# Loading the first weights of each recurrence step ahead of the wait for h

## The edit

A helper `multiply_loaded` builds a matmul that does not load weights but uses those already loaded. In each step the weights of the first matmul are loaded by an instruction of its own ahead of the wait for `h_ready`, and the first matmul, behind the wait, uses them. The other eight matmuls are as before and in the same order.

```diff
+            def multiply_loaded(into, weights, moving):
+
+                return pe.add_instruction(mybir.InstMatmult(
+                    name=nc.get_next_instruction_name(), engine=mybir.EngineType.PE, ins=[pe.lower_ap(moving), pe.lower_ap(weights)], outs=[pe.lower_ap(into)],
+                    start_tensor_calc=False, stop_tensor_calc=False, tile_size=(P, P), tile_position=(0, 0),
+                    bass_skip_group_check=True, ldweights=False))
+
...
                     def gate_sum(gate, summed):
                         into = bank(NGATE * k + gate)[:, col:col + 1]
-                        for part in range(1, -1, -1):
-                            nc.tensor.matmul(into, Vparts[:, gate, part, :], h_high[:, q, 0:1],
+                        if gate == 0:
+                            multiply_loaded(into, Vparts[:, 0, 1, :], h_high[:, q, 0:1])
+                        else:
+                            nc.tensor.matmul(into, Vparts[:, gate, 1, :], h_high[:, q, 0:1],
                                              start=False, stop=False, skip_group_check=True)
+                        nc.tensor.matmul(into, Vparts[:, gate, 0, :], h_high[:, q, 0:1],
+                                         start=False, stop=False, skip_group_check=True)
                         nc.tensor.matmul(into, Vlow[:, gate, :], h_low[:, q:q + 1],
                                          start=False, stop=True, skip_group_check=True).then_inc(summed, 1)
 
+                    nc.tensor.ldweights(Vparts[:, 0, 1, :])
                     pe.wait_ge(h_ready, t + 1)
                     gate_sum(0, i_summed)
```

## The program it belongs to

```python
def step(carry, xs):
    h, c = carry
    xi_t, xf_t, xg_t, xo_t = xs
    i_t = jax.nn.sigmoid(xi_t + h @ V_i)
    f_t = jax.nn.sigmoid(xf_t + h @ V_f)     # reaches no output
    g_t = jnp.tanh(xg_t + h @ V_c)
    o_t = jax.nn.sigmoid(xo_t + h @ V_o)
    c_new = h * c + i_t * g_t
    h_new = o_t * jnp.tanh(c_new)
    return ((h_new, c_new), h_new)
(_, _), hs = lax.scan(step, (h0, c0), (xi, xf, xg, xo))
...
x = x + _L1_ffn_ref(_layernorm(x, axis=-1)[None], ...)[0]
```

## Where the time went without the edit

| | before |
|---|---|
| median of 3 runs | 2867.71 us (2866.27 to 2871.64) |
| the profiled execution's own time | 2865.86 us |
| its span in the profile | 2864.1 us |
| busy PE / PEld | 2377.1 us (83%) / 1223.0 us (43%) |
| busy DVE / ACT | 1742.3 us (61%) / 1452.3 us (51%) |
| granted TensorE clock, mean | 0.99 |
| L469 matmuls (V's remainder and high part) | 12288, 166 ns mean |
| L469 loads | 12288, 96 ns mean |
| PEld idle ahead of L469's loads, until DVE's L939 | 1234.6 us |
| `keep_busy` matmuls (L440) | 6076, 350 ns mean |
| chain that ended last, by engine | ACT 42%, PE 30%, DVE 17%, issue 10% |

### Profiler output for the unedited kernel

How to read it: one execution, slowest core, us unless ns; L and a number is a source line. 1 busy time by engine, 2 the same in 40 slices (tenths; PEclk the granted TensorE clock), 3 DMA queues, 4 the chain that set the end, 5 groups by cost and what they waited for, 6 DMA issues and landing times.

```text
span 2864.1 us, 80371 instructions
## 1 busy us (share of the span) xinstructions
PE 2377.1 (83%) x27014; PEld 1223.0 (43%) x27014; DVE 1742.3 (61%) x13013; ACT 1452.3 (51%) x8454; POOL 31.3 (1%) x34
## 2 busy tenths in 40 slices
PE   4989878888888888888888888888888888888887
PEld 4764465434344443443334434344444443434443
DVE  6457787555555555555555555555555555555555
ACT  5432135555555555555555555555555555555554
POOL 0000031000000000000000000000000000000000
PEclk9999989999999999999999999999999999999999
DMA  7010000000000000000000000000000000000000
GB/s 259 1 38 0 0 1 7 2 2 2 2 2 2 2 2 2 2 2 2 2 2 2 2 2 2 2 2 2 2 2 2 2 2 2 2 2 2 2 2 16
DMA packets 12883, 27.68 MB, mean 10 GB/s; under 512 B 1972, under 2 KB 9655, under 8 KB 10423
## 3 DMA queue, kind: packets, MB, share of 16 engines
q1 hardware_dynamic: 10406, 22.02, 2.2%
q10 hardware_dynamic: 2064, 0.55, 0.1%
HBM read 21.52 MB, written 1.05 MB: 8 GB/s over the span
## 4 chain that ended last, share of the span: by engine, by line
ACT 42%; PE 30%; DVE 17%; issue 10%; DMA 1%; SPq 0%; DVEq 0%; ACTq 0%
ACT work L635 25%; PE psum L469 15%; DVE work L939 13%; ACT work L626 11%; ACT psum L628 5%; PE psum L384 4%; PE psum L471 3%; PE psum L328 3%; PE psum L440 2%; PE psum L341 1%; DVE work L860 1%; DMA work<-in_adj_dram 1%; DVE FT L898 1%; PE psum L448 1%; PE psum L364 1%
## 5 line engine op out<-in xcount | busy, mean ns | idle before, releaser
L440 PE MATMUL psum<-MASKT,identity_b 128*128 128x448 bf16 x6076 | 1477.5, 350 | 0.0
L469 PEld LDWEIGHTS psum<-work,MASK 128*128 128x128 f16 x12288 | 543.9, 96 | 1235.6 <-DVE work L939 1234.6
L469 PE MATMUL psum<-work,MASK 128*128 128x1 f16 x12288 | 722.1, 166 | 394.8 <-DVE work L939 392.1
L626 ACT ACTIVATE work<-psum 128x1 f32<-128x1 f32 x2048 | 350.8, 171 | 1102.5 <-PE psum L471 1102.5
L635 ACT ACTIVATE work<-psum,work 128x3 f32<-128x3 f32 x2048 | 726.5, 355 | 8.6 <-DVE work L947 5.7
L934 DVE TENSOR_TENSOR work<-work 128x2 f32<-128x2 f32 x2048 | 329.1, 161 | 572.6 <-ACT work L630 572.6
L471 PE MATMUL psum<-work,MASK 128*128 128x1 f16 x6144 | 642.8, 163 | 0.0
L939 DVE CUSTOM_DVE_ANT_0 work<-work 128x5 f16<-128x5 f32 x2048 | 344.3, 168 | 311.7 <-ACT work L635 26.2
L440 PEld LDWEIGHTS psum<-MASKT,identity_b 128*128 128x128 bf16 x6076 | 436.1, 95 | 183.4
L471 PEld LDWEIGHTS psum<-work,MASK 128*128 128x128 f16 x6144 | 505.1, 96 | 0.0
L944 DVE SCALAR_TENSOR_TENSOR work<-psum,work 128x1 f32<-128x1 f32 x2048 | 432.7, 211 | 3.7 <-issue 3.7
(11 more groups left out here) (135 smaller groups left out, 1030.3 us busy)
## 6 DMA issues: line engine op xcount, KB each, us to landing
work<-in_adj_dram SPq DMA_DIRECT2D x16, 1024.0 KB, 5.0
work<-in_L_ffn_Wd_dram SPq DMA_DIRECT2D x4, 512.0 KB, 6.2
out_dram<-work SPq DMA_DIRECT2D x4, 256.0 KB, 2.3
work<-in_L_ffn_bd_dram SPq DMA_DIRECT2D x1, 512.0 KB, 6.4
W<-in_L_ffn_W_dram ACTq DMA_DIRECT2D x1, 256.0 KB, 2.8
watt<-in_L_gnn_w_att_dram ACTq DMA_DIRECT2D x2, 64.0 KB, 5.6
work<-in_L_gnn_Wq_dram SPq DMA_DIRECT2D x1, 64.0 KB, 8.2
Wfc<-in_L_gnn_W_fc_dram ACTq DMA_DIRECT2D x1, 64.0 KB, 5.9
```

The costliest lines, as they stand in the source:

```text
L440: nc.tensor.matmul(bank(b)[:, HALF:CH], identity_b[:], MASKT[:, part % NGATE, 0:CH - HALF], start=False, stop=False, skip_group_check=True)
L469: nc.tensor.matmul(into, Vparts[:, gate, part, :], h_high[:, q, 0:1], start=False, stop=False, skip_group_check=True)
L626: nc.scalar.activation(sig_i[:, q], bank(NGATE * k)[:, col:col + 1], ACT.Sigmoid, scale=1.0 / SCALE_G).then_inc(i_ready, 1)
```

## Timing with the edit

Faster: a run takes 1.2% less time than it did.

| | before | after |
|---|---|---|
| median | 2866.99 us (2864.96 to 2871.64, 4 runs) | 2831.82 us (2826.82 to 2835.31, 4 runs) |
| ratio | | 0.9875, 95% interval 0.9861 to 0.989 |
| the profiled execution's own time / its span | 2865.86 / 2864.1 us | 2829.23 / 2827.5 us |
| busy PE / PEld | 2377.1 / 1223.0 us | 2346.5 / 1363.8 us |
| granted TensorE clock, mean | 0.99 | 0.99 |

The kernel is 35.2 us faster. The recurrence has 2048 steps, each waiting for the one before. Over 2048 steps that is 17.2 ns a step; the ends of the ratio's interval make it 15.4 to 19.5 ns. All other stages are untouched, and the granted clock is 1.00 in every stretch from 700 to 2700 us in both profiles, the upper of its two levels (2.4 GHz).

What follows compares the result with a forecast made beforehand. The prediction took a serial chain of 2048 recurrence steps of 1.15 us, some 2,360 of 2868 us, to bound the kernel. About 16 ns saved a step, 33 us in all, gave 2835 us, range 2812 to 2867.

Steps and rivals of the forecast that it cites:

- What is taken from TensorE's start is taken from the step: Recurrence step: TensorE idles until DVE ends h, the rest follows rigidly, so the whole gain, about 16 ns, shortens each step.
- Over the nine small matmuls to ACT and back: Chain within a recurrence step: from DVE, which ends h, over all nine small matmuls to ACT and back; step 1.15 us.
- The size: First matmul of each step: about 16 ns saved, between 10 and 24, from matmuls lasting 163 ns in median, 178 at most.
- Of such a pair the load is a part: Small matmuls of a step: load and matmul pairs take 25 ns each, and the load is a part of that.
- The feared other side: Wait between first matmul and its load releases later or stops later loads running ahead: about 2886 us; slower given 0.10.
- The range: Whole kernel: 2812 to 2867 us around 2835, from 10 to 24 ns a step; milder case leaves the time unchanged.

## Afterwards

### Why the prediction was right, and where two of its readings were not

The change loads the weights of each recurrence step's first matmul ahead of the wait for h, so that only the matmul waits. The forecast was 2835 us from a gain of 16 ns a step; measured were 2831.82 us, 17.2 ns a step.

**The main cause** is that this load no longer stands between the arrival of h and the first matmul. With the same load and the same bare matmul, but the load behind the wait, the kernel took 2870.6 us, the time of before (2869.8 us beside it; ratio 0.9998, 0.9985 to 1.001). With the weights loaded early and then loaded again behind the wait it took 2867.82 us (0.9995, 0.9984 to 1.0005). So neither the form of the instruction nor earlier work of TensorE gives the gain, to within some 5 us by these intervals. The empty place between wait and matmul gives it.

**What is taken from TensorE's start is taken from the step: held, but for 2 to 3 ns.** The forecast had TensorE idle until h comes and everything behind it follow rigidly. The median step in the trace shrank from 1155 to 1138 ns, and 17 ns times 2048 is 35 us, the measured difference. Of 20 ns saved up to ACT's first read, 2 to 3 came back between the long tanh and DVE.

**"Over the nine small matmuls to ACT and back": failed.** The chain of the step runs over six of them at most. In the profile after, the long tanh starts at 1501.66 us, before ACT has ended its read of the output gate (1501.72), and DVE's work on that gate ends 0.15 us before it starts to make h. The last three matmuls are off the chain. In the profile before it is the same (1502.04 against 1502.10). The sum didn't suffer: the first matmul stands at the head of the chain either way, and the forecast took nothing from the later eight.

**The size: held.** The load's record lasts 95 to 96 ns, but the forecast took 15 ns, from the longest matmuls of 178 ns among those of 163, and rounded it up to 16. In the kernel with the load back behind the wait, where the first matmul has a line of its own, all of these last 177 to 178 ns; with the load ahead they last 163 to 164. The starts say the same: from the first matmul to the second it was 39 ns and is 25. That is 14 ns. The forecast left the matmul's own start where it was; it came 6 ns sooner behind DVE's write of h (233 to 227 ns), and with what came back this makes 17. That the forecast's 16 lies so near is in part luck, as it had neither the 6 ns nor what came back. Whether the 14 ns are the first matmul's wait for its own load or a delay of the second pair stays open.

**"Of such a pair the load is a part": failed.** The forecast saw 25 ns from one load and matmul to the next and took the load as a share of it. With the second matmul's load left out too (it then used the first one's weights), the kernel took 2833.0 us, 0.987 of the time before, no less than with the change alone (2831.82 us, 0.9875), and the two matmuls without a load between them still started some 25 ns apart. So 25 ns are the distance of these two matmuls with a load between them or without, and the second load costs nothing. The seven loads behind it were not tried one by one; their matmuls keep the same 25 ns. The sum didn't suffer, since the 15 ns came from the durations and not from the pair. But whoever had priced the second load at 17 ns by this reading would have got nothing.

**The feared other side: did not come.** A wait that sits between a matmul and its load was to be released later, or to keep the next loads from running ahead, for about 2886 us. The release isn't later (0.04 us against 0.05). The next load does stay behind the wait, starting at 1501.15 us with the first matmul. That is free: the second matmul starts 25 ns behind the first, as it does with no load between them, though the load's record lasts 95 to 96 ns.

**The range** of 2812 to 2867 us was wider than its own terms. A gain of 10 to 24 ns a step is 20 to 49 us, thus 2819 to 2848 us, and the measured 35.2 us lies inside. The upper end covers a wait that takes back just what is saved, but not the 2886 us.

### What to carry to other kernels

In a serial chain where TensorE idles until its moving operand comes, a weight load directly behind the wait can cost time once for each wait, here 17 ns of 1155: load ahead and let the bare matmul wait. Look for that price in how much farther the second matmul starts behind the first than the later ones behind each other (39 ns against 25), and in the gap ahead of the first, not in the load's own 96 ns. Leaving out the second load as well saved nothing here, so only the first was worth moving. Before summing up a chain, look at when each gate's result is needed: here a third of the matmuls was off it.

### What the runs showed of the hardware that was not expected

- Two weight loads with no matmul between them start 0.04 us apart, and the extra one lengthened the step by 37.7 ns (2947.1 against 2869.8 us), over twice the 17 ns of a load directly ahead of its matmul.
- Two one-column matmuls on the same loaded weights keep about 25 ns between their starts, no less than with a 128x128 load between them (2833.0 us with that load left out, 2831.82 with it).
- The busy time of weight loads rose by 141 us (1223.0 to 1363.8) while the kernel got 35.2 us faster: a load that leaves a cluster of overlapping loads counts in full. In this chain of waits the figure says nothing of the time.
